# Graph convolution with residual norm: capped row sums, squares behind a whole group, one product moved

**Profiler page.** How to read it: one execution, slowest core, us unless ns; L and a number is a source line. 1 busy time by engine, 2 the same in 40 slices (tenths; PEclk the granted TensorE clock), 3 DMA queues, 4 the chain that set the end, 5 groups by cost and what they waited for, 6 DMA issues and landing times.

```text
span 506.1 us, 14916 instructions
## 1 busy us (share of the span) xinstructions
PE 450.1 (89%) x5680; PEld 240.4 (48%) x5680; DVE 409.3 (81%) x772; ACT 344.4 (68%) x965; POOL 338.0 (67%) x323
## 2 busy tenths in 40 slices
PE   4788589999999998999899998989899898999992
PEld 2444334455445454555455544545454544555540
DVE  4699769689998899788989799879999798975433
ACT  3488848777678668677768767865877767885321
POOL 0378826785778857985878757884789667882100
PEclk9999999999999999999999999999999999999997
DMA  8889979999699987999799979998899979950020
GB/s 260 288 319 387 318 271 265 384 351 333 201 346 339 385 256 223 387 364 337 226 376 365 361 236 319 344 387 266 232 377 376 317 247 293 365 166 3 1 63 21
DMA packets 104983, 143.71 MB, mean 284 GB/s; under 512 B 39376, under 2 KB 39376, under 8 KB 104912
## 3 DMA queue, kind: packets, MB, share of 16 engines
q1 hardware_dynamic: 101120, 141.84, 82.1%
q10 hardware_dynamic: 3792, 0.92, 0.8%
HBM read 138.54 MB, written 4.19 MB: 282 GB/s over the span
## 4 chain that ended last, share of the span: by engine, by line
PE 30%; DMA 15%; ACT 3%; DVE 2%; issue 2%; SPq 1%; ACTq 0%; DVEq 0%
PE y L1141 14%; DMA w_ring<-in_adj_dram 11%; PE y L1155 6%; PE mirror L1060 5%; DMA out_dram<-res 4%; PE turned L1114 4%; SPq L566 1%; PE mirror L1133 1%; ACT back L903 1%; ACT summed_row L877 1%; ACT y_t L909 1%; DVE x_scaled L720 0%; PE turned L1133 0%; DVE s_store L692 0%; DVE mirror L676 0%
## 5 line engine op out<-in xcount | busy, mean ns | idle before, releaser
L645 POOL TENSOR_TENSOR colacc<-colacc,s_store 128x512 f32<-128x512 f32 (+2 forms) x232 | 265.4, 1144 | 57.0 <-DVE s_store L692 28.3
L676 DVE TENSOR_TENSOR mirror<-mirror,w_ring 128x512 f32<-128x512 f32 (+1 forms) x320 | 180.9, 611 | 43.7 <-DMA w_ring<-in_adj_dram 21.8
L1141 PE MATMUL y<-s_store,x_scaled 128*64 128x512 f32 (+3 forms) x640 | 200.1, 545 | 4.1 <-DVE x_scaled L720 4.0
L692 DVE TENSOR_TENSOR s_store<-mirror,a_store 128x512 f32<-128x512 f32 (+1 forms) x320 | 179.2, 602 | 14.4 <-PE y L1141 13.0
L903 ACT ACTIVATE back<-turned 128x512 f32<-128x512 f32 x210 | 116.8, 595 | 89.1 <-PE turned L1114 51.5
L877 ACT ACTIVATE summed_row<-s_store 128x512 uint8<-128x512 f32 (+1 forms) x320 | 177.0, 565 | 0.0
L1155 PE MATMUL y<-back,x_scaled 128*64 128x512 f32 (+3 forms) x504 | 161.6, 532 | 0.0
L1060 PEld LDWEIGHTS mirror<-ident,w_ring 64*128 64x128 f32 x2176 | 89.5, 149 | 122.5 <-issue 66.4
L1060 PE MATMUL mirror<-ident,w_ring 64*128 64x64 f32 x2176 | 113.5, 242 | 18.7 <-DMA w_ring<-in_adj_dram 11.2
L1114 PE MATMUL turned<-ident,s_store 64*128 64x64 f32 x1680 | 73.3, 226 | 12.4 <-ACT back L903 12.4
L1141 PEld LDWEIGHTS y<-s_store,x_scaled 128*64 128x64 f32 x640 | 53.8, 137 | 61.2 <-issue 47.6
(11 more groups left out here) (73 smaller groups left out, 212.3 us busy)
## 6 DMA issues: line engine op xcount, KB each, us to landing
w_ring<-in_adj_dram SPq DMA_DIRECT2D x256, 512.0 KB, 7.3
x_in<-in_x_dram SPq DMA_DIRECT2D x8, 512.0 KB, 7.2
out_dram<-res SPq DMA_DIRECT2D x6, 512.0 KB, 7.3
out_dram<-res ACTq DMA_DIRECT2D x1, 512.0 KB, 3.9
out_dram<-w_ring ACTq DMA_DIRECT2D x3, 128.0 KB, 2.6
res<-in_L_gnn_U_dram SPq DMA_DIRECT2D x1, 128.0 KB, 4.0
out_dram<-w_ring SPq DMA_DIRECT2D x1, 128.0 KB, 2.3
w_col<-in_L_gnn_w_scale_dram ACTq DMA_DIRECT2D x1, 0.5 KB, 3.4
```

The source lines that it names most:

```text
L645: pool.tensor_tensor(acc, acc, chunk, ALU.add).then_inc(cols_added, 1)
L676: dve.tensor_tensor(chunk, chunk, row_halves(w_blocks(m, k, col0 // P, KB)), ALU.add).then_inc(summed, 1)
L692: dve.tensor_tensor(row_halves(s_store[:, at:at + width]), mirrored_chunk(parity, c), row_halves(a_store[:, a0:a0 + width]), ALU.mult).the ...
L1141: pe.matmul(y[lane(J), J % 2, P * block0:SB], x_scaled[:, KB * I + k, :], s_store[:, at:at + SB - P * block0], start=first[J] == ("natural ...
```

**Starting point.**

| what | value |
|---|---|
| time, median of 3 runs | 511.69 us (507.35 to 513.61) |
| the profiled execution's own time | 507.88 us |
| its span | 506.1 us |
| PE (TensorE matmul) busy | 450.1 us, 89% |
| DVE (VectorE) busy | 409.3 us, 81% |
| ACT (ScalarE) busy | 344.4 us, 68% |
| POOL (GpSimd) busy | 338.0 us, 67% |
| DMA queue of the loads | 82.1% of 16 engines' span |
| ScalarE's copies (L903) | 210, 595 ns each |
| ScalarE's row sums (L877), with their accumulator reads | 320, 177.0 us and 64.0 us |

**Reference program.**

```python
Ws = 0.5 * (W + jnp.swapaxes(W, -1, -2))
A = jax.nn.sigmoid(U @ U.T)
K = Ws * A[None, :, :]
deg = jnp.maximum(K.sum(axis=-1), EPS)
d = jax.lax.rsqrt(deg)
K = K * d[:, :, None] * d[:, None, :]
y = w_scale * jnp.einsum('bnm,bmc->bnc', K, x)
out = _layernorm(x + y, axis=-1)
```

**Change tried.**

- `SQUARE_AT` goes from tile 8 to tile 9. Tiles 8 and 9 are one group, so ScalarE's squares stand behind both copies of the group instead of between them.
- `VARIANCE_AT` goes from pair 7 to pair 8 on VectorE.
- ScalarE's row sums behind a group's copies: at most three chunks at a time, and none behind the group that has the squares. Before, all chunks that were known to be ready were taken, in pairs.
- In TensorE's order, `g27` (the half group with the last products that read unit (0,0)) stands in front of `m19` and `t15` instead of behind them.

```diff
-MEAN_AT, VARIANCE_AT = 4, 7
+MEAN_AT, VARIANCE_AT = 4, 8
 RESIDUAL_AT, CENTRE_AT, NORMALISE_AT = 5, 9, 16
-SQUARE_AT, ROOT_AT = 8, 11
+SQUARE_AT, ROOT_AT = 9, 11
+
+ROWS_AT_ONCE = 3
...
     "middle": """
         m2 t0 y0 t1 g0 m3 t2 m4 g1 m5 g2 m6 t3 g3 g4 m7 t4 g5 g6 m8 t5 g7 g8 g9 m9 t6 g10 g11 t7 m10 g12 g13 t8
         m11 g14 g15 m12 t9 g16 g17 m13 t10 g18 m14 t11 g19 g20 m15 t12 g21 m16 g22 g23 m17 t13 g24 g25 m18 t14
-        g26 m19 t15 g27 g28 g29 a0 g30 s0 a1 g31 s1""",
+        g26 g27 m19 t15 g28 g29 a0 g30 s0 a1 g31 s1""",
...
                         multiplied = [ring_before("pair", m) for what, m in order[:i] if what == "m"]
-                        ready = max((n + 1 for what, n, earlier in multiplied if what == "pair" and not earlier), default=0)
-                        for c in range(2 * rows, NC if kind == "s" else 2 * ready):
+                        ready = 2 * max((n + 1 for what, n, earlier in multiplied if what == "pair" and not earlier), default=0)
+                        with_squares = kind == "t" and any(n == SQUARE_AT for n, _ in GROUPS[item][1])
+                        until = NC if kind == "s" else rows if with_squares else min(ready, rows + ROWS_AT_ONCE)
+                        for c in range(rows, until):
                             sum_row(b, parity, c)
-                        rows = max(rows, ready)
+                        rows = max(rows, until)
...
                 if b == B - 1:
-                    for c in range(2 * rows, NC):
+                    for c in range(rows, NC):
                         sum_row(b, parity, c)
```

More of the change, by code:

```diff
@@ L303 @@
         m11 g14 g15 m12 t9 g16 g17 m13 t10 g18 m14 t11 g19 g20 m15 t12 g21 m16 g22 g23 m17 t13 g24 g25 m18 t14
-        g26 m19 t15 g27 g28 g29 g30 g31""",
+        g26 g27 m19 t15 g28 g29 g30 g31""",
     "end": """
```

**After the run.** The kernel now needs 1.2% more time.

The changed kernel is slower. Its ratio to the kernel before is 1.0121, with a 95% interval of 1.0065 to 1.0176: on 510 us that is 6.2 us (3.3 to 9.0). The medians of six runs each are 517.37 and 510.22 us. Disturbed executions are left out of every ratio, but not of the medians; the profiled execution of the changed kernel took 524.9 us (span 523.0), so its totals are read with care, and lengths are taken from inside a batch at full clock.

The account below looks back on a forecast made before the run. No unit had much slack: over 55 us TensorE's matmuls were busy 52.48 us, DMA 0.97 of the time. 7.6 minus about 4.5 us, about half the rest lost to loads, saved 1 to 2 of 511.69: 510.0 us, range 504 to 516.

Parts of the forecast that it names:

- The squares behind both copies: ScalarE's squares move behind both copies of a group: TensorE's 1.27 us wait goes, up to 7.6 us over six batches.
- ScalarE will stand about 3 us for the late reciprocal: Variance one pair later on VectorE: reciprocal about 2.4 us later, ScalarE waits about 3 us, up to three sums behind.
- 0.5 to 1 us reaches TensorE per batch: Part of ScalarE's wait for the late variance that was estimated to reach TensorE: 3 to 6 us lost in all.
- About half of what is left goes to the loads: Of 7.6 minus about 4.5 us, about half was expected lost to waits for loads, leaving 1 to 2 us saved.
- The clock was left out of the sum: TensorE's granted clock: the prediction's sum has no term for it.
- The moved product is worth nothing: Product of (0,0) before the last pair: VectorE's 1.60 us wait shortens by some 0.6 us, counted as nothing in time.
- The 0.70 us that TensorE stood ahead of the column sums: End of a batch's pairs: TensorE's 0.70 us wait stays, since the column sums next wait for GpSimd's gapless additions.
- The strongest way to a slower time: Variance wait delays copies over 2 us; TensorE loses 1.5 us more in six batches, squares win nothing: about 520 us.

**Why the prediction was wrong.**

The prediction was 510.0 us, 1 to 2 us faster than before. The kernel became 1.2% slower, 6.2 us on 510 (medians of 517.37 and 510.22 us).

The main cause is that the variance was moved one pair later on VectorE while ScalarE's root of it stayed where it was. ScalarE then stands 3.3 us a batch for VectorE's reciprocal, 19.7 us in six batches against 2.2 before, does three row sums, and only then makes the copies that TensorE waits for; TensorE stands 2.27 us in each of six batches, and in some of them its clock then falls to half. With the root alone moved behind the next group's copies, the ratio to before went from 1.0121 to 0.9905. With the variance alone put back behind its old pair it was 0.9972, and with the three sums alone taken from behind the root it was 0.9863. None of these three intervals touches that of the change.

Step by step:

- **The squares behind both copies win up to 1.27 us in each of six batches, 7.6 us.** Right, and a little more. The wait is gone, and TensorE reaches the next-but-one group's transposes 1.5 us earlier in a batch (15.1 instead of 16.6 us), about 9 us in all.
- **ScalarE will stand about 3 us for the late reciprocal, with up to three sums behind it.** Right: 3.3 us, and three sums of 1.5 us together. The way there was a little different: counted from the batch's first product, the reciprocal came 1.5 us later and not 2.4 (16.9 instead of 15.4 us), since VectorE no longer stood 0.25 us for the squares and its operation on `var` took 0.54 us instead of 1.13; ScalarE came to it 1.5 us earlier.
- **Of this, 0.5 to 1 us reaches TensorE per batch, 3 to 6 us in all.** This is the step that failed. TensorE waited 2.27 us, and from the transposes named above to those of the next group it lost 2.4 us against the kernel before (from 1.5 us ahead to 0.9 behind), 14 us in all. The prediction gives no working for its 0.5 to 1 us. It is what a TensorE would have lost that came to the next group when it used to, 19.05 us into the batch, and found its copies done at 19.9. But TensorE comes 1.5 us earlier, since the squares no longer hold it up, and it meets copies that are 1.5 us later than before (they begin 265.44 - 246.63 = 18.8 us into the batch, before 255.03 - 237.73 = 17.3). The gain of the first step was thus the first part of the wait. The sum of the two terms is 9 - 14 = -5 us, not +3.
- **About half of what is left goes to the loads.** In the changed kernel nothing was left. With the root one group later the next group's transposes start 1.5 us earlier than in the kernel before, 9 us in six batches, and 4.8 us of the time were saved (0.95% of 510), while TensorE's waits for loads rose from 11.2 to 20.6 us. About half did get lost there; how much of it to the loads alone is not shown, as the mean granted clock was lower too (0.987 to 0.994).
- **The clock was left out of the sum.** After the wait of 2.27 us the granted clock fell from 2.4 to 1.2 GHz in four of six batches of the profiled execution. One such stretch took 4.64 us for work that takes 3.02 us at the full clock. The term stood at nothing; its size is an open end, below.
- **The moved product is worth nothing.** Its wait on VectorE fell by 0.74 us (0.6 forecast), and the next wait grew by 0.73 us. By time it stays open: with the product alone put back the ratio was 1.0089, with an interval from 0.9973 to 1.0205. The 0.70 us that TensorE stood ahead of the column sums was said to stay; in the batch looked at it went, as TensorE came to them 1.3 us later (51.1 us into the batch instead of 49.8).
- **The strongest way to a slower time, a late variance that costs TensorE 1.5 us more a batch and wins nothing from the squares, about 520 us.** That mechanism was the one that acted. It was priced at 8 us and cost 6.2; only its second half was off, since the squares' gain was made and then spent. It was named, but kept out of the likeliest case and out of the range, which ended at 516 us.

The three parts are worth different things together and alone. The late variance in the kernel before cost at most 0.65% (1.0028, 0.9991 to 1.0065), since there ScalarE reached the root later and stood 1.8 us. With the whole change but the old rule for the row sums the ratio was 1.0044 (1.0000 to 1.0088), and TensorE's wait 1.44 us. With the new rule it is 1.0121 and 2.27 us; the waits differ clearly, but the intervals of the two ratios overlap.

In 3.29 us of standing, with chunks ready to be summed, ScalarE did none of the later sums, nor the copies behind them: the wait is passed on to all that stands behind it. By a remark of the Trainium skill, "Perfetto Trace Analysis", section "Tensor Engine Instruction (MATMUL, LD_WEIGHTS)", the execution queues of ScalarE, VectorE and GpSimd are strictly first in, first out. The trace agrees, with these 3.29 us.

What stays open is how much of the 6.2 us is the clock. The loss does not need it: two batches of the changed kernel at full clock took 57.06 and 57.43 us, two of the kernel before 55.73 and 56.39, so 1.3 and 1.0 us more. But the clock has a share. The mean granted clock is 0.980 in the four executions on which the ratio of the changed kernel rests, and 0.993 in 26 of the kernel before; 0.013 of 514 us is 6.7 us of clock, an estimate. By the same count the stretch that took 4.64 instead of 3.02 us lost 1.7 us of clock (0.38, 0.50, 0.50 and 0.33 in its four windows), so a microsecond of lost clock cost about one of time there. The dates of the batches alone give 5 us. Together this is more than the 6.2 us measured, so not all of it reaches the end, and no run separates the two. The lower clock does come from the change's waits, at least in part: with the variance alone put back it was 0.991 to 0.995, and with the three sums alone taken away 0.992 to 0.995.

In the first 130 us, before any batch has squares, the profiled executions already differ: the first product of the first such batch starts at 126.5 us in the kernel before, at 131.4 us in the changed one, and between 128.9 and 133.6 us in the kernels with a part of the change undone. Some of this is chance: the kernel before with the variance late, which does the same work up to there, has 128.8 us, with a stretch at half clock at 90 to 95 us. No run separates the rest from the change.

**What to carry to other kernels.**

When a producer is moved on one engine, move its consumer on the other by as much, or put the consumer behind the work that others wait for; here one constant, the root one group later, turned 1.2% slower into 1% faster. Behind an instruction that may wait, put first what another engine needs (the copies), and work for which nobody waits (the sums) last. And when a change removes one wait and adds another a little later in the same queue, don't price them one by one: date the engine that waits through both, since the time won at the first is spent at the second.

**What the runs showed of the hardware.**

The granted clock of TensorE fell to half after single stops of 2.27 us in an otherwise full batch, in four of six batches (behind one of the four TensorE also waited 1.45 us for a load). Waits for loads did the same: in the kernel without sums behind the root it fell at 152 and 268 us, right behind waits of 3.52 and 2.38 us for a load, and with the variance put back it fell at 208 us behind two shorter stops close together, of 0.84 and 0.98 us. In the kernel before, with stops of up to 1.28 us in its six batches, it did not fall between 60 and 496 us. But it isn't a matter of the length alone: after stops of equal length, at 151 us and at 266 us in the same execution of the changed kernel, it fell once and stayed once. The Trainium skill, "TensorE: Matmul & The Clock Gate", section "What's actually happening", describes the low clock as the default that activity releases. The trace agrees so far that the low clock follows idle time and ends with TensorE busy again: it fell behind the stop that ended at 151.33 us, and was full again from 156 us on.

Since that stretch took 1.6 us more than the same work at full clock, a stop of 2.27 us can cost 3.9 us, an estimate. In the kernel with only the product put back the clock fell at 153, 269 and 327 us, right behind three of its six stops of 2.27 us; it fell at 443 us behind a fourth that was followed by a wait of 0.96 us for a load, and at 174 us behind a wait of 1.57 us for a load.
